# Row sums of an attention kernel: runs of four exponential tiles added up on VectorE before the product with the ones

## The edit

For full tiles the run has four slots instead of two: DVE adds slot 1 to slot 0 in slot 0's buffer, then each further tile to the sum so far, and writes the result over the buffer of the tile before, so the sum wanders from buffer to buffer and the earlier ones come free. One product with the ones follows per run, on the third buffer. Tiles on the diagonal of layer 0 stay in pairs. An additional wait holds each later addition for the one before it.

```diff
--- before.py
+++ after.py
@@ -551,16 +551,32 @@
             self.slot_exp[g] = tok
             self.hp_exp_done[hp] = tok
 
-        def pair_sum(i):
-
-            hp, qb, kt, nkt, r, c0 = slots[i]
-            if kt % 2 == 0:
+        def run_of(i):
+
+
+
+            kt, r = slots[i][2], slots[i][4]
+            w = 4 if r < 0 else 2
+            return i - kt % w, i - kt % w + w - 1
+
+        def run_sum(i):
+
+
+            c0 = slots[i][5]
+            first, last = run_of(i)
+            if i == first:
                 return
             g = base + i
-            lo, hi = (self.slot(k).rearrange("p (h c) -> p h c", h=2)[
-                :, :, c0:512] for k in (g - 1, g))
-            t_sum[i] = P.dve(lambda e: e.tensor_tensor(lo, lo, hi, ALU.add),
-                             self.slot_exp[g], t_ctx[i - 1])
+            view = lambda k: self.slot(k).rearrange(
+                "p (h c) -> p h c", h=2)[:, :, c0:512]
+            out, new = view(g - 1), view(g)
+            acc = out if i == first + 1 else view(g - 2)
+            t_sum[i] = P.dve(lambda e: e.tensor_tensor(out, acc, new,
+                                                       ALU.add),
+                             self.slot_exp[g], t_ctx[i - 1],
+                             t_sum.get(i - 1) if i > first + 1 else None)
+            if i > first + 1:
+                self.slot_free[g - 2] = t_sum[i]
 
         def ctx(i):
             hp, qb, kt, nkt, r, c0 = slots[i]
@@ -587,19 +603,21 @@
         def sums(i):
 
             hp, qb, kt, nkt, r, c0 = slots[i]
-            if kt % 2 == 0:
+            first, last = run_of(i)
+            if i != last:
                 return
             g = base + i
-            c0 = slots[i - 1][5]
+            c0 = slots[first][5]
             waits = [t_sum[i]]
-            if kt == 1:
+            if kt == last - first:
                 waits += z_free[0]
             for h in range(2):
                 tok = self.mm(
                     self.bank(5, 512 - c0, c0, 64 * h, 64 * h + 64),
                     self.ones[:, 0:64],
-                    self.slot(g - 1)[:, h * 512 + c0:h * 512 + 512], kt == 1,
-                    kt == nkt - 1, *(waits if h == 0 else []), sig=(h == 1),
+                    self.slot(g - 1)[:, h * 512 + c0:h * 512 + 512],
+                    kt == last - first, kt == nkt - 1,
+                    *(waits if h == 0 else []), sig=(h == 1),
                     pos=(0, 64 * h))
             self.slot_free[g - 1] = tok
             self.slot_free[g] = [t_ctx[i], t_sum[i]]
@@ -649,7 +667,7 @@
                 rate = units / (work[hp] - 2048)
                 credit = 0.0
             if 1 <= i <= n:
-                pair_sum(i - 1)
+                run_sum(i - 1)
             if i + 1 < n:
                 if slots[i + 1][0] != hp:
                     drain(fill)
```

## What the kernel has to compute

```python
scores = jnp.einsum('bqhd,bkhd->bhqk', Q, K) / math.sqrt(D_K)
causal = jnp.tril(jnp.ones((Sx, Sx), dtype=bool))
scores = jnp.where(causal, scores, -jnp.inf)
attn = jax.nn.softmax(scores, axis=-1)
out = jnp.einsum('bhqk,bkhd->bqhd', attn, V).reshape(Bx, Sx, N_HEADS * D_K)
return out @ W_o
...
# layer 1: the same without the mask
probs = jax.nn.softmax(scores, axis=-1)
ctx = jnp.einsum('bhqk,bhkd->bhqd', probs, v)
```

## Where the time went without the edit

| what | value |
| --- | --- |
| time, median of 3 runs | 3628.44 us (3626.51 to 3630.68) |
| profiled execution, its own time | 3627.63 us |
| its span on the slowest core | 3626.1 us |
| PE busy | 3224.9 us (89%) |
| DVE busy | 2244.4 us (62%) |
| ACT busy | 1979.3 us (55%) |
| chain that ended last | PE 73%, DVE 13%, ACT 7%, DMA 4% |

### One profiled run, no edit

One profiled execution on the slowest core, in us unless ns is written; L12 is line 12 of the kernel. 1 busy time (PEld: TensorE's weight loads), 2 busy tenths in 40 slices (PEclk: granted clock), 3 DMA queues, 4 the chain that ended last, 5 costly groups with the idle time before them and its releaser, 6 DMA issues.

```text
span 3626.1 us, 56197 instructions; the slowest of 8 cores (3614.7 to 3626.1 us)
## 1 busy us (share of the span) xinstructions
PE 3224.9 (89%) x23100; PEld 1319.3 (36%) x23100; DVE 2244.4 (62%) x3930; ACT 1979.3 (55%) x2263; POOL 164.6 (5%) x319
## 2 busy tenths in 40 slices
PE   1899979999989999997738999799999899999976
PEld 0333335444543333332313333354445333333322
DVE  2688677644755555555646876776447555556565
ACT  1699743000249999983126996420002599998811
POOL 0011000000000000000000100000000000000000
PEclk9999989999999999998869999799999999999988
DMA  6011032330020110004270110233200111100043
GB/s 150 10 29 31 19 63 47 59 53 1 1 36 22 35 29 22 16 13 93 57 211 14 30 28 22 57 59 56 44 1 1 39 28 29 29 22 13 16 90 122
DMA packets 66946, 153.68 MB, mean 42 GB/s; under 512 B 32856, under 2 KB 34008, under 8 KB 62336
## 3 DMA queue, kind: packets, MB, share of 16 engines
q0 software_dynamic: 16688, 78.29, 12.3%
q1 hardware_dynamic: 50000, 71.80, 6.3%
HBM read 209.95 MB, written 17.31 MB: 63 GB/s over the span
## 4 chain that ended last, share of the span: by engine, by line
PE 73%; DVE 13%; ACT 7%; DMA 4%; issue 2%; SPq 1%; POOL 0%; DVEq 0%; ACTq 0%; POOLq 0%
PE ps L290 40%; PE ps L288 31%; ACT pool L547 4%; SPq L310 1%; PE ps L303 1%; DVE pool L562 1%; DVE xres L760 1%; DMA xres<-x 1%; DVE bn L367 1%; DVE bn L365 1%; DMA pool<-zr 1%; ACT at L547 1%; DVE pool L583 1%; DVE pool L697 1%; DVE pool L392 1%
## 5 line engine op out<-in xcount | busy, mean ns | idle before, releaser
L290 PE MATMUL ps<-pool 128*64 128x512 bf16 (+4 forms) x12200 | 1660.9, 366 | 63.7 <-ACT pool L547 22.1
L547 ACT ACTIVATE pool<-ps,negc 128x1024 bf16<-128x1024 f32 (+3 forms) x1332 | 1371.8, 1065 | 150.5 <-PE ps L290 133.8
L288 PE MATMUL ps<-pool 128*128 128x512 bf16 (+4 forms) x5412 | 1178.5, 373 | 72.0 <-DVE xres L760 34.2
L290 PEld LDWEIGHTS ps<-pool 128*64 128x64 bf16 (+1 forms) x12200 | 546.1, 104 | 1124.6 <-issue 743.1
L288 PEld LDWEIGHTS ps<-pool 128*128 128x128 bf16 (+2 forms) x5412 | 507.3, 100 | 672.6 <-issue 59.5
L380 ACT ACTIVATE lnv<-mv,cst 128x2 f32<-128x2 f32 x80 | 23.4, 293 | 1066.1 <-DVE mv L368 1066.1
L1117 DVE SCALAR_TENSOR_TENSOR xres<-ps,w,xres 128x512 f32<-128x512 f32 x512 | 382.5, 747 | 327.3 <-PE ps L288 323.7
L562 DVE TENSOR_TENSOR pool<-pool 128x1024 bf16<-128x1024 bf16 (+1 forms) x500 | 321.7, 643 | 277.0 <-PE ps L290 261.7
L547 ACT ACTIVATE at<-ps,negc 128x1024 bf16<-128x1024 f32 (+1 forms) x332 | 354.8, 1069 | 38.2 <-PE ps L290 32.5
L290 PE MATMUL ps<-pool,auxb 128*64 128x512 bf16 (+3 forms) x1620 | 282.4, 378 | 20.8 <-DVE pool L413 12.1
L303 PE MATMUL ps<-auxb,pool 128*128 128x128 bf16 x1024 | 90.4, 243 | 177.4 <-DVE pool L392 116.0
(11 more groups left out here) (134 smaller groups left out, 1604.2 us busy)
## 6 DMA issues: line engine op xcount, KB each, us to landing
pool<-zr SPq DMA_DIRECT2D x256, 128.0 KB, 2.8
pool<-w_exp POOLq DMA_DIRECT2D x16, 2048.0 KB, 16.9
xres<-x SPq DMA_DIRECT2D x16, 1024.0 KB, 43.6
out<-xres SPq DMA_DIRECT2D x16, 1024.0 KB, 5.6
pool<-w_l1qk POOLq DMA_DIRECT2D x16, 512.0 KB, 5.5
pool<-w_l0o POOLq DMA_DIRECT2D x2, 2048.0 KB, 40.3
zt<-pool POOLq DMA_DIRECT2D x256, 2.0 KB, 1.6
pool<-w_l1v POOLq DMA_DIRECT2D x8, 512.0 KB, 6.3
```

The lines of the kernel that those rows point to most:

```text
L288: return self.P.pe(lambda e: e.matmul(out, lhsT, rhs, start=start, stop=stop), *after, sig=sig)
L290: return self.P.pe(lambda e: e.matmul(out, lhsT, rhs, start=start, stop=stop, tile_position=pos), *after, sig=sig)
L547: tok = P.act(lambda e: e.activation(at[:, :, c0:512], src, AF.Exp, bias=bias, scale=1.0), t_s[i], self.slot_free.get(g - 5), self.t_negc[hp],
```

## A guess before measuring

It took PE and ACT as level in layer 1, and ACT with DVE already busy in layer 0. Gains of 20 and 2 us over two sequences gave 3628 - 44 = 3584, moved to 3588 us, range 3562 to 3618.

## Measured

The edit hardly moved the run time (-0.31%).

The kernel after takes 0.9969 of the time before (95% interval 0.9958 to 0.998), so about 11 us less than 3629 us. The two profiled executions took 3627.63 and 3612.0 us.

The account below looks back on a forecast made before the run.

Parts of the forecast that it names:

- moved to 40: Whole kernel: forecast time moved from 3584 to 3588 us for longer waits for DVE in layer 1.
- The failed step: layer 0: Layer 0 attention: ACT waits only 3.3 + 4.2 us for PE in 182 us, so 2 us of gain per sequence.
- DVE's rise: Layer 0: 48 more additions of 0.69 us, 33 us per sequence, take DVE from 82% to about 89%.
- The named way to the slow side: Both layers: late evictions and additions from DVE's queue cost 0.1 us a slot, more likely 3645 us; chance of slower 0.08.
- Layer 1: Layer 1 attention: freed PE time gains 20 us per sequence, as bursts of filler work still make ACT wait.
- some allowance for DVE: Layer 1: longer waits for DVE, allowed for by moving the forecast from 3584 to 3588 us.
- The bound of 27 us: Layer 1: freed PE time worth at most 0.053 us a slot, 27 us per sequence, plus a little in the last head pair.
- The price of a pair of matmuls: Products with the ones: about 0.28 us of PE per pair, 36 us less per sequence in layer 1, 13 in layer 0.
- The length of an addition: DVE: 0.69 us per addition, 88 us more per sequence in layer 1 and 33 in layer 0.

Follow-up runs that it names:

- the products alone: Kernel before with the first pair's product with the ones left out of every four full tiles, additions unchanged; layer 0 at 338.5, layer 1 at 579.8 us a sequence.

## Afterwards

### Why the prediction was wrong

The prediction was 44 us of gain, moved to 40, from removing PE work at the products with the ones; measured were 11 us (ratio 0.9969, interval 0.9958 to 0.998), and 15.6 between the profiled executions. The direction was right, the size was too high by a factor of two and a half to three and a half, and the sign of one of its two terms (layer 0, layer 1) was wrong.

**The main cause.** Less work on PE gained, and the additions that paid for it on DVE took most of it back. With half of the products with the ones on full tiles left out and no addition more (half of those tiles is then missing from the denominators), layer 0 fell from 344.2 to 338.5 us a sequence and layer 1 from 604.9 to 579.8: 30.8 us a sequence, 62 in all. The kernel with the additions too had 352.3 and 589.1 us: 13.8 and 9.3 us a sequence given back, 46 in all. What is left is 15 us. The first figure contains that two buffers come free earlier, the second that buffers wait for the added additions. The additions alone, with all products in place and a result that nobody used, made the kernel 1.0075 times as long (interval 1.0051 to 1.0099), about 27 us.

**The failed step: layer 0,** the causal attention. It was priced at 2 us of gain a sequence and lost 8.1. The argument was that ACT waits little for PE there (7.5 us in 182), so that little can be gained, and a fuller DVE would cost about as much as it brought. DVE's rise was seen rightly (from 82% to about 89%; measured in head pairs 1 to 5: 155.65 of 194 us, then 175.25 of 201 us, 80% to 87%), but no price was put on it. It has one: 48 additions of 0.69 us are 33 us of DVE, and they cost 13.8 us on top of the relieved PE, 0.42 us for each us (338.5 to 352.3 us). Of the 28.6 us between the sum of 44 us and the 15.4 us in the stage times, 20.2 us are layer 0's. With the runs of four in layer 1 only, layer 0 was back at 344.6 us and the kernel took 0.9914 of the time before, about 31 us less. The named way to the slow side, evictions and sums late out of DVE's queue, was the mechanism at work in layer 0; its price of 0.1 us a slot (one pair of heads, block of queries and tile of keys) over both layers rested on no row. The stage times show a net loss of 8.1 us over 320 slots, 0.025 us a slot.

**How DVE's time gets onto the path at 80% busy.** It has three customers: PE's projections of the next head pair wait for its evictions from PSUM, the product with the ones for its sum, and a later exponential for a buffer that an addition releases. At 241.75 to 242.84 us of the kernel after, a square for the norm bound, the last addition and an eviction stand one behind the other on DVE; at the addition PE stood 0.55 us and ACT 0.76 us. In 182 us of layer 0 ACT's waits for PE went from 7.5 to 3.8 us, those behind DVE's additions from 1.2 to 8.7 us, and PE's waits for DVE from 6.2 to 9.1 us. So a part of DVE's idle time was not where work arrived.

**It is DVE's time, not the chain of additions.** The chain, in which each addition of a run of four waits for the one before, was a rival. A kernel with as many products and additions as after, but with unchained sums, had layer 0 at 351.8 us against 352.3. It still held two buffers for each added addition, so that run leaves held buffers open as a cause. Taking other work off DVE in layer 0 (the squares for the norm bound, 7 x 8 of 0.424 us or 24 us a sequence within the stage), with the chain and the held buffers left in place, brought layer 0 from 352.3 to 340.4 us, and to 337.3 from 344.2 in the kernel before. It also takes the square out of the chain to the norm bound, but PE's waits at that chain were no shorter without it (3.7 us in head pairs 1 to 5 of layer 0, 2.9 us with it). So the same relief is worth more where DVE is fuller, 11.9 against 6.9 us, and the kernel before paid for it already. The held buffers are then the way by which a late addition reaches ACT, and what they would cost with DVE on time was not measured. In layer 1 the unchained kernel was faster by 1.6 us a sequence; the chain may have that share there.

**Layer 1.** It was priced at 20 us a sequence, less some allowance for DVE, and gained 15.8. The direction was right, and fewer products alone gave 25.1 us. The bound of 27 us that it was held against was no bound, though: it took the slot's 1.165 us less the 1.112 us of one exponential, and the records of exponentials in a row overlap. With the products halved 321 of them, 357 us in sum, stand in 355 us that still have 15.2 us of idle time; and the 30.9 us of idle time for 389 exponentials before are 0.079 us a slot, or 41 us a sequence, an estimate. That 25.1 lies close to 27 is in part luck; it lies as close to the PE time that was freed (27 us, below). The additions then took 9.3 us, 0.1 for each of 88 us of DVE work, against 4 us allowed for the entire kernel. The waits of head pairs 1 to 5 of layer 1 show where. Before:

```profile
PE ps L290 <- DVE m L431: 3.3, 5, 0.7
PE ps L290 <- DVE pool L1351: 3.3, 5, 0.7
```

After:

```profile
PE ps L290 <- DVE m L431: 7.0, 5, 1.4
PE ps L290 <- DVE pool L1369: 4.3, 5, 0.9
...
PE ps L290 <- DVE pool L599: 2.8, 8, 0.7
ACT pool L547 <- DVE pool L574: 2.3, 7, 0.7
```

L431 belongs to the norm bound, L1351 (L1369 after) to a projection's eviction, L599 to the context's, L574 to the additions. PE's waits for DVE doubled, 14.1 against 6.9 us (0.3 of these behind an addition), and were 7.6 us with the products halved and no addition more. Those at the norm bound and the projection come once per head pair, and each is longer; that this is because more additions stand before them is the reading of these rows, not a test.

Two small parts of the 9.3 us are not waits for DVE. The mean full exponential of layer 1, over the cores, was 1116.8 ns in the kernel after and 1114.0 ns with the products halved, 1.4 us for 512 of them; why is open. And TensorE's clock was granted at its lower level (1.2 GHz) for 11.6 us a sequence against 7.9 us (medians). Among the cores of the kernel after each further us of it went with about 0.2 us of stage time, so this is under 1 us, an estimate.

**The price of a pair of matmuls** was taken as 0.28 us, from the busy time over the pairs. Between before and the products alone, PE's busy time in head pairs 1 to 5 of layer 1 fell from 357.71 to 340.85 us for 80 pairs: 0.21 us each. So the 36 us of PE time a sequence were 27, an estimate from this. The prediction went by its bound of 27 us, the smaller of the two, and so this did not change its sum.

**The length of an addition and its cost.** The Trainium skill, in "VectorE: DVE Perf Modes", section on the TRN2 errata, gives the time of an fp32 tensor_tensor as its columns plus 151 cycles, at 0.96 GHz. Taken over to 1024 columns of bf16 at two a cycle, the estimate is (512 + 151) / 0.96 = 691 ns. The trace agrees: 689 ns. The length of the additions was never in question, only what they cost. On that, the Trainium skill, in "Perfetto Trace Analysis", section "Identifying the Most-Contended Engine", tells the reader to take the engine of highest occupancy (for TensorE it judges by other figures) and to optimize that first. By it, layer 0 before was ACT's (183.89 of 194 us) and not DVE's (155.65). The runs here limit this: leaving 24 us of squares out on DVE gained 6.9 us a sequence in that stage, more than the 5.7 us of halving the products on a PE with 182.16 us busy.

### What to carry to other kernels

Work moved from one engine to another has a price on the one that takes it, even where its busy share is well under the others': here 0.42 us for each us of work where DVE went from 80 to 87% busy, 0.10 where it went from 58 to 74%, both with PE relieved. Put that price into the sum for each stage by itself, and where a stage's prices and gains have different signs, make the change in one stage only; here that gave about 31 us, against 11 us of the full change (15.6 us between the profiled executions). To find the price, add the work with a result that nobody uses, and take the relief without the work: the two runs and the full change tell the gain, the cost and what they do to each other. Look in both at which buffers come free earlier or later, since that is part of what they measure. And take the room above an engine's work from its idle time, not from its slot time less the mean record, where records overlap.

### What the runs showed of the hardware

The gain of less PE work and the cost of more DVE work do not add up. In layer 1 the additions cost 4.1 us a sequence while PE was the fuller engine (604.9 to 609.0) and 9.3 us once PE was relieved (579.8 to 589.1); in layer 0 it was 10.2 and 13.8. The reading that fits is that DVE's delays were partly hidden while PE held the stage up.

Full exponentials of 1.11 us that follow each other on ACT overlap in their records: four took 4.22 us, of which the last took 1.11 us, so they started about 1.04 us apart.
